# A recommender tower: pairs over 39 fields with stacked float32r squares, a late load of W2 and its unsplit fields among the rounds

## The chip, the cores and the metric

The kernel runs on one core of one Trainium2 chip. The metric is the device time of one execution in microseconds (us), lower is better. Engines are called PE (TensorE), DVE (VectorE), ACT (ScalarE), POOL (GpSimd) and SP (SyncE, which here only issues DMAs).

## The reference

For 512 rows, 39 ids each pick a 16-wide row from a table (`e`, 512 x 39 x 16). Three cross layers follow, and then a three-layer perceptron. Cut to what matters:

```python
x0 = xk = e                                   # [B, 39, 16]
for W in (f0, f1, f2):                        # (39*39, 128), (128*39, 128), (128*39, 128)
    z = jnp.einsum('bfd,bgd->bfgd', x0, xk).reshape(b, f * g, d)
    cur = jnp.einsum('bpd,pm->bmd', z, W)
    outs.append(cur)
    xk = cur
z = jnp.sum(jnp.concatenate(outs, axis=1), axis=-1)          # [512, 384]
h = jnp.concatenate([z, dense_ctx], axis=1)                  # [512, 400]
h = jnp.maximum(h @ W_top1 + b_top1, 0.0)                    # 512 wide
h = jnp.maximum(h @ W_top2 + b_top2, 0.0)                    # 256 wide
y = h @ W_top3
```

## The kernel before, in words

The 512 x 16 columns (row, dimension) are cut into 16 chunks of 512 columns, a chunk into 4 tiles of 128. One body handles one chunk `c`; bodies 1 to 14 are one hardware loop, 0 and 15 are written out. In every engine's body, `(k, g)` means tile `k`, field group `g` of 10 (groups of four fields, the last of three), and the tables at the top of the file say at which `(k, g)` an extra step stands. Each engine runs its own instructions in order.

- **Layer 1 (X1).** The layer is symmetric in its two inputs, so only pairs of fields with a cyclic distance of 0 to 20 are formed, on 40 fields (one is padding). `rot` holds, for each of `ZT` = 7 steps `z`, the fields shifted by 3z, 3z+1, 3z+2 (42 x 3 = 126 partitions). `form_pairs` (DVE, L636) multiplies `rot[z]` with the copy of the unshifted fields that ACT keeps in PSUM (`SPREAD`, `keep_spread`, L492), and `weigh_pairs` (PE, L784) contracts the product with `w0[z]` in plain float32 into the bank X1. In body `c` these steps are done for chunk `c + 1`, at `PAIRS_AT` and `WEIGH_AT`.
- **Layer 2 (Y).** X1 is split into a high float32r part `x1h` (ACT) and a rest `x1l` (DVE), w1 likewise, and each group of fields takes three float32r matmuls (L844 to L846) into one of five banks Y. ACT (groups 0, 2, 4, 6; L533) and DVE (the others; L680) multiply by the field's value and sum; POOL adds the parts up (L404 to L430) to `x2`.
- **g_part (L805)** turns a tile's `x2` by a diagonal matrix into MISC, and ACT stores it in `G` (L503), the moving side of layer 3.
- **Loads.** POOL gathers the rows for later chunks by indirect DMA (10 per chunk, `GATHERS_AT`). When the last has landed, SP writes them to a DRAM scratch (`store_x0`, five DMAs, L294 and L298), waits for these, and loads `spread`, the seven `rot` and `x0c` (`load_x0`, L318 to L330). DVE needs the first two `rot` at (0, 3).
- **Layer 3 and the rest.** Behind the loop PE does the parts of the first dense layer that do not need layer 3 (`first_layer`, L823; four of them stand in body 15 by `LAYER_AT`), then five rounds of eight fields (the last of seven): ACT makes the high half of w2 and G (L599, L603), DVE the low half (L751, L755), PE three float32r matmuls per field (L937 to L939). Then `out2` leaves PSUM (L761), and the rest of the perceptron follows (L823, L954, L958, L960, L770).

## Time and profile before

| | |
|---|---|
| median of 3 runs | 654.13 us (653.99 to 654.28) |
| the profiled execution | 654.47 us, of which its span is 652.6 us |
| PE busy | 637.0 us (98%) |
| DVE busy | 527.6 us (81%) |
| POOL busy | 483.6 us (74%) |
| ACT busy | 428.8 us (66%) |
| granted PE clock | 0.997 of full speed |

The span runs from the first to the last instruction; the execution's own time is 1.9 us more. PE is busy nearly throughout, so what counts is where PE spends or waits. A matmul's end in the trace is modelled, so the distance from one start to the next says what it costs on PE, not its duration. The first 36 us are the start of chunk 0; then a body takes some 35.6 us.

### The profile page before, as it was taken

Reading aid. Unit: us, or ns where it says so; the run is one execution under the profiler, and the core shown is the slowest. Engines: PE = TensorE matmul, PEld = TensorE weight load, DVE = VectorE, ACT = ScalarE, POOL = GpSimd, SP = SyncE. Lnnn points to the kernel's source line nnn. Section 1 sums busy time; section 2 is a strip of 40 time slices with the busy share of each in tenths; the row PEclk is TensorE's granted clock in tenths of the full one; section 3 lists DMA queues with packets and bytes.
Section 4 is the critical chain, followed back from the end, with each engine's and each line's share of the span. In section 5 each row is a group of like instructions: output and inputs, shape, how many; then the busy total and the mean of one; then the engine's idle time right before and its main releaser. Section 6 shows DMA issues by size and latency. Waiting matters only on the chain.

```text
span 652.6 us, 13185 instructions
## 1 busy us (share of the span) xinstructions
PE 637.0 (98%) x2611; PEld 473.0 (72%) x2611; DVE 527.6 (81%) x1684; ACT 428.8 (66%) x1358; POOL 483.6 (74%) x502
## 2 busy tenths in 40 slices
PE   6899999999999999999999999999999999998998
PEld 6676777777777777777777787777777777876673
DVE  3777979897888878897979888887879898876892
ACT  2655766667766667676677776676666667774871
POOL 6787887878797888888887888879887865656000
PEclk9899999999999999999999999999999999999999
DMA  6464304040402113040404031220404040100000
GB/s 211 130 172 176 102 15 133 3 143 2 139 8 90 56 48 98 13 134 12 134 3 143 3 111 35 78 67 13 134 12 134 3 142 0 58 28 2 0 0 0
DMA packets 32588, 45.44 MB, mean 70 GB/s; under 512 B 7444, under 2 KB 15688, under 8 KB 32318
## 3 DMA queue, kind: packets, MB, share of 16 engines
q1 hardware_dynamic: 27422, 43.97, 20.8%
q0 software_dynamic: 5152, 1.32, 2.5%
q8 instruction: 5, 0.08, 0.0%
q14 instruction: 9, 0.07, 0.0%
HBM read 42.68 MB, written 2.58 MB: 69 GB/s over the span
## 4 chain that ended last, share of the span: by engine, by line
PE 89%; DMA 3%; DVE 2%; POOL 2%; SPq 2%; issue 1%; ACT 1%; ACTq 0%; DVEq 0%; POOLq 0%
PE Y L844 21%; PE Y L845 21%; PE Y L846 21%; PE X L784 14%; PE MISC L805 5%; POOL emb L389 2%; DMA rot<-x_scratch 1%; PE Y L823 1%; PE Y L954 1%; PE Y L937 1%; SPq L323 1%; PE Y L939 1%; PE Y L938 1%; DVE accd L680 1%; PE MISC L794 1%
## 5 line engine op out<-in xcount | busy, mean ns | idle before, releaser
L680 DVE SCALAR_TENSOR_TENSOR accd<-Y,x0t,accd 128x128 f32<-128x128 f32 x1216 | 335.1, 342 | 55.0 <-PE Y L846 53.7
L533 ACT ACTIVATE prod<-Y,x0t 128x128 f32<-128x128 f32 x1024 | 290.8, 376 | 60.5 <-PE Y L846 58.0
L844 PE MATMUL Y<-w1h,x1h 128*128 128x512 f32 (+1 forms) x640 | 296.8, 464 | 2.0 <-DVE x1l L739 2.0
L845 PE MATMUL Y<-w1l,x1h 128*128 128x512 f32 (+1 forms) x640 | 248.1, 388 | 0.0
L846 PE MATMUL Y<-w1h,x1l 128*128 128x512 f32 (+1 forms) x640 | 246.7, 385 | 0.0
L383 POOL DMA_INDIRECT emb<-in_tables,rows_now x140 | 134.1, 958 | 34.3 <-issue 22.3
L844 PEld LDWEIGHTS Y<-w1h,x1h 128*128 128x128 f32 x640 | 120.5, 188 | 48.1 <-DVE accd L680 10.9
L845 PEld LDWEIGHTS Y<-w1l,x1h 128*128 128x128 f32 x640 | 120.8, 189 | 43.6 <-issue 19.2
L846 PEld LDWEIGHTS Y<-w1h,x1l 128*128 128x128 f32 x640 | 120.6, 188 | 24.1
L784 PE MATMUL X<-pairs,w 126*128 126x512 f32 (+1 forms) x224 | 113.0, 588 | 2.3 <-DVE pairs L636 2.1
L404 POOL TENSOR_TENSOR sum<-prod 128x512 f32<-128x512 f32 x64 | 82.7, 1292 | 28.0 <-ACT prod L533 27.1
L418 POOL TENSOR_TENSOR sum<-sum,accd 128x512 f32<-128x512 f32 x64 | 82.9, 1296 | 26.9 <-DVE accd L680 25.8
L503 ACT COPY G<-MISC 128x320 f32 (+1 forms) x64 | 47.5, 743 | 83.7 <-PE MISC L805 82.7
L680 DVE SCALAR_TENSOR_TENSOR accd<-Y,x0t,prod 128x128 f32<-128x128 f32 x256 | 71.9, 343 | 32.3 <-ACT prod L533 23.1
L411 POOL TENSOR_TENSOR sum<-sum,prod 128x512 f32<-128x512 f32 x64 | 82.5, 1288 | 8.7 <-POOL rows_now L379 2.8
L636 DVE TENSOR_TENSOR pairs<-rot,SPREAD 126x512 f32<-126x512 f32 (+1 forms) x112 | 74.4, 668 | 2.8 <-DMA rot<-x_scratch 2.8
L423 POOL TENSOR_TENSOR sum<-sum 128x256 f32<-128x256 f32 x64 | 47.0, 734 | 5.0
L784 PEld LDWEIGHTS X<-pairs,w 126*128 126x128 f32 x224 | 41.4, 189 | 12.1 <-DVE pairs L636 5.1
L483 ACT ACTIVATE diag<-x0t,mask 32x156 f32<-32x156 f32 x128 | 46.9, 412 | 0.8
L805 PE MATMUL MISC<-diag,x 128*128 128x320 f32 x128 | 44.9, 432 | 0.0
L499 ACT CAST x1h<-X 128x384 fp32r<-128x384 f32 (+1 forms) x30 | 11.2, 373 | 37.4 <-DVE out L647 20.8
L805 PEld LDWEIGHTS MISC<-diag,x 128*128 128x128 f32 x128 | 23.7, 189 | 14.5 <-issue 14.1
(105 smaller groups left out, 326.0 us busy)
## 6 DMA issues: line engine op xcount, KB each, us to landing
rot<-x_scratch SPq DMA_DIRECT2D x105, 252.0 KB
spread<-x_scratch SPq DMA_DIRECT2D x15, 252.0 KB
w<-in_w SPq DMA_DIRECT2D x1, 2496.0 KB, 11.5
emb<-in_tables,rows_now POOLq DMA_INDIRECT x140
x_scratch<-emb SPq DMA_DIRECT2D x42, 50.0 KB
rot<-x_scratch SPq DMA_DIRECT2D x7, 189.0 KB
x0c<-x_scratch SPq DMA_DIRECT2D x15, 78.0 KB
G<-in_w SPq DMA_DIRECT2D x1, 1024.0 KB, 4.9
```

The costliest lines, as they stand in the source:

```text
L383: nc.gpsimd.indirect_dma_start(out=to[:, i, :], out_offset=None, in_=args["tables"], in_offset=bass.IndirectOffsetOnAxis(ap=rows[:, i:i + ...
L404: nc.gpsimd.tensor_tensor(sum4[:, :], prod[:, par, 1, :], prod[:, par, 2, :], ALU.add).then_inc(pool_step, 1)
L411: nc.gpsimd.tensor_tensor(sum4[:, :], sum4[:, :], prod[:, par, 3, :], ALU.add).then_inc(pool_step, 1)
L418: nc.gpsimd.tensor_tensor(sum4[:, :], sum4[:, :], accd[:, par, :, :].rearrange("p a m -> p (a m)"), ALU.add).then_inc(pool_step, 1)
L533: done = nc.scalar.activation(prod[:, par, a, i * M:(i + 1) * M], Y[(k * NG + g) % NY][:, i * M:(i + 1) * M], ACT.Copy, scale=x0t[:, k, f: ...
L636: nc.vector.tensor_tensor(pairs[0:rows, z % NZ, cols], rot[0:rows, z, cols], SPREAD[0:rows, cols], ALU.mult).then_inc(pairs_ready, 1)
L680: nc.vector.scalar_tensor_tensor(out=acc, in0=src, scalar=x0t[:, k, f:f + 1], in1=other, op0=ALU.mult, op1=ALU.add).then_inc(acc_step, 1)
L784: nc.tensor.matmul(X1[:, cols], w0[0:rows, z, :], pairs[0:rows, z % NZ, cols], start=(z == 0), stop=(z == ZT - 1)).then_inc(pairs_used, 1)
L805: nc.tensor.matmul(MISC[:, 0:FP * TB], x2[:, k % 2, :], diag[:, k, :, :].rearrange("p b f -> p (b f)"), start=True, stop=True).then_inc(g_ ...
L844: nc.tensor.matmul(out_y, x1h[:, here], w1h[:, cols], start=True, stop=False)
L845: nc.tensor.matmul(out_y, x1h[:, here], w1l[:, cols], start=False, stop=False)
L846: nc.tensor.matmul(out_y, x1l[:, here], w1h[:, cols], start=False, stop=True).then_inc(y_done, 1)
```

## The change

Layer 1. Pairs now run over the 39 real fields. Squares (a field with itself) are taken out of the pairs: the shifts 1 to 20 for the first 32 fields fill five full steps of 128 partitions, the shifts 1 to 18 for the last seven fields make a sixth step of 126, with a spread of its own (`spread_high`), which stays in SBUF. The squares take a step of their own: three copies of the 39 fields are loaded under each other, DVE squares them (117 partitions), ACT makes the float32r high part of all 117, DVE overwrites the first copy with the low part, and one float32r matmul contracts 117 rows with a stack of high and low halves of their weights. In chunk 0 the squares are one plain float32 matmul.

```diff
-REST_LOADS = ZT - FIRST_LOADS - MID_LOADS
-PAIRS_AT = {(0, 3): 0, (0, 5): 1, (0, 8): 2, (1, 1): 3, (1, 5): 4, (1, 7): 5, (1, 9): 6}
-WEIGH_AT = {(0, 7): 0, (0, 9): 1, (1, 2): 2, (1, 5): 3, (1, 9): 4, (2, 2): 5, (2, 5): 6}
+REST_LOADS = ZT - FIRST_LOADS - MID_LOADS + 1
+PAIRS_AT = {(0, 3): 0, (0, 5): 1, (0, 8): 2, (1, 1): 3, (1, 5): 4, (1, 7): 5}
+WEIGH_AT = {(0, 7): 0, (0, 9): 1, (1, 2): 2, (1, 5): 3, (1, 9): 4, (2, 2): 5}
+SQUARES_AT, SQUARES_HIGH_AT, SQUARES_LOW_AT, WEIGH_SQUARES_AT = (1, 9), (2, 1), (2, 5), (2, 8)
+            def high_squares(c):                      # ACT
+                act.wait_ge(squares_ready, c)
+                act.wait_ge(squares_used, c)
+                nc.scalar.copy(sq_halves[0:SQ_ROWS, :], squares[0:SQ_ROWS, :]).then_inc(squares_high, 1)
+            def form_squares(c, first=False):         # DVE
+                dve.wait_ge(x0c_in, c * (16 * SQ_COPIES) + 16)
...
+                nc.vector.tensor_tensor(squares[0:rows, cols], x0_copies[0:rows, cols], x0_copies[0:rows, cols],
+                                        ALU.mult).then_inc(first_squares if first else squares_ready, 1)
+            def low_squares(c):                       # DVE
+                dve.wait_ge(squares_high, c)
+                nc.vector.tensor_tensor(sq_halves[SQ_LOW, :], squares[SQ_LOW, :], sq_halves[SQ_LOW, :].bitcast(fp32),
+                                        ALU.subtract).then_inc(squares_low, 1)
+            def weigh_squares(c):                     # PE
+                pe.wait_ge(squares_low, c)
+                pe.wait_ge(w0_low, 1)
+                nc.tensor.matmul(X1[:, :], w0_halves[0:SQ_ROWS, :], sq_halves[0:SQ_ROWS, :],
+                                 start=False, stop=True).then_inc(squares_used, 1)
```

The next pieces are from PE's order in the loop body, tile 2, behind group 5 (the last Y matmul of the group stands first). Before:

```order
L846 MATMUL Y<-w1h,x1l 128x512
L779 REGISTER_ALU
L784 MATMUL X<-pairs,w 128x512
L816 ISA
L844 MATMUL Y<-w1h,x1h 128x512
L845 MATMUL Y<-w1l,x1h 128x512
```

Of the changed kernel, the same tile behind group 8:

```order
L957 MATMUL Y<-w1h,x1l 128x512
L889 MATMUL X<-sq_halves,w_halves 128x512
L929 REGISTER_ALU
L955 MATMUL Y<-w1h,x1h 128x384
L956 MATMUL Y<-w1l,x1h 128x384
```

The seventh plain float32 matmul on `pairs` is gone, and one on `sq_halves` stands three groups later, ahead of the last group of the tile.

Loads. `rot`, the spreads and the copies of x0 now lie in the memory of `w2`. So w2 (2496 KB) is loaded no longer at the start, but when the last chunk's pairs, squares and transposes are done. The store has a sixth DMA, and its wait now includes the squares of the chunk before; the copies of x0 are three loads.

```diff
+                few = F - full * FPS
+                sp.dma_start(bass.AP(tensor=scratch_t, offset=full * FPS * CHUNK + GS * GPC * D,
+                                     ap=[[FPS * CHUNK, 1], [CHUNK, few], [1, SPARE * D]]),
+                             where[GROWS + full:128, 0:few * SPARE, :].rearrange("j (f i) d -> j f (i d)", f=few)
+                             ).then_inc(scratch_in, 16)
...
-            sp.dma_start(w2[:, :, :].rearrange("p f m -> p (f m)"), args["w2"]).then_inc(w2_in, 16)
...
+            sp.wait_ge(pairs_ready, NCH * ZT)
+            sp.wait_ge(squares_ready, NCH - 1)
...
+            sp.wait_ge(xt_done, NCH)
+            sp.dma_start(w2[:, :, :].rearrange("p f m -> p (f m)"), args["w2"]).then_inc(w2_in, 16)
             sp.wait_ge(pairs_used, NCH * ZT)
```

SP's order in the loop, before (`rot`, `spread`, `x0c` are tiles of their own):

```order
L294 DMA x_scratch<-emb 40x2x160 x3
L298 DMA x_scratch<-emb 40x1x32 x2
L312 ISA
L315 ISA
L318 DMA spread<-x_scratch 126x1x512
L323 DMA rot<-x_scratch 126x1x512 x7
L330 DMA x0c<-x_scratch 39x512
```

Of the changed kernel (`w` is the memory of `w2`, which now holds them all):

```order
L322 DMA x_scratch<-emb 39x2x160 x3
L327 DMA x_scratch<-emb 35x1x32
L327 DMA x_scratch<-emb 40x1x32
L332 DMA x_scratch<-emb 4x1x32
L346 ISA
L356 ISA
L359 DMA w<-x_scratch 128x1x512
L363 DMA w<-x_scratch 128x1x512 x5
L368 DMA w<-x_scratch 126x1x512
L371 DMA w<-x_scratch 126x1x512
L352 DMA w<-x_scratch 39x512 x3
```

One store more stands ahead of the loads, the big loads are eight as before, and two small ones more stand at the end.

Behind the loop. Two parts of the first dense layer leave body 15 and stand behind it, and the last turn of `x2` moves ahead of the fourth part there. Four rounds of eight split fields remain; fields 32 to 38 are taken unsplit, as plain float32 matmuls, two ahead of each of the first three rounds and one ahead of the last. At the end `out2`, the matmuls on it, the second half of h2 and y are done in two halves of 256 columns.

```diff
-LAYER_AT = {(1, 3): (0, 0), (1, 5): (1, 0), (1, 7): (0, 1), (1, 8): (1, 1)}
+LAYER_AT = {(1, 3): (0, 0), (1, 7): (1, 0)}
...
+            first_layer(0, 1)
+            first_layer(1, 1)
             pe.wait_ge(prod_ready, NT * AG)
             pe.wait_ge(acc_step, NT * DF)
             first_layer(0, 2)
             first_layer(1, 2)
             first_layer(0, 3)
+            g_part(NT - 1, NCH - 1, TPC - 1)
             first_layer(1, 3)
-            g_part(NT - 1, NCH - 1, TPC - 1)
             pe.wait_ge(g_stored, NT)
...
+            def weigh_plain(r):
+                for f in range(PLAIN_FIRST[r], PLAIN_FIRST[r + 1]):
+                    nc.tensor.matmul(OUT2P[:, :], w2[:, f, :], G[:, f, :], start=(f == SPLIT_FIELDS), stop=False)
...
+            for i, half in enumerate(halves):
+                pe.wait_ge(out2_ready, i + 1)
+                for m in range(H1 // 128):
+                    done = nc.tensor.matmul(H1P[m][:, half], wt1[:, 2, m * 128:(m + 1) * 128], out2[:, half],
+                                            start=False, stop=(i == 1))
```

PE's order right behind the last group of body 15, before:

```order
L846 MATMUL Y<-w1h,x1l 128x384
L805 MATMUL MISC<-diag,x 128x320
L823 MATMUL Y<-out,rot 128x512
L823 MATMUL Y<-rot 128x512
L823 MATMUL Y<-out,rot 128x512
L823 MATMUL Y<-rot 128x512
L805 MATMUL MISC<-diag,x 128x320
L823 MATMUL X<-G,rot 128x512
```

Of the changed kernel:

```order
L957 MATMUL Y<-w1h,x1l 128x384
L916 MATMUL MISC<-diag,x 128x320
L934 MATMUL SPREAD<-out,pairs 128x512
L934 MATMUL SPREAD<-dense,pairs 128x512
L934 MATMUL Y<-out,pairs 128x512
L934 MATMUL Y<-dense,pairs 128x512
L934 MATMUL Y<-out,pairs 128x512
L916 MATMUL MISC<-diag,x 128x320
L934 MATMUL Y<-dense,pairs 128x512
L934 MATMUL X<-G,pairs 128x512
```

Two matmuls into SPREAD now stand ahead of the first one that needs the last banks Y freed, and one into Y stands between the last turn and the first that reads its stored result.

## Rows read from the trace of the kernel before

**Rows 1.** The page: busy us of each engine, and the issue of w2 (us to landing).

```profile
PE 637.0 (98%) x2611; PEld 473.0 (72%) x2611; DVE 527.6 (81%) x1684; ACT 428.8 (66%) x1358; POOL 483.6 (74%) x502
...
w<-in_w SPq DMA_DIRECT2D x1, 2496.0 KB, 11.5
```

**Rows 2.** Windows of body length: stretch, its us, busy us (instructions) of each engine.

```profile
356.70:392.29 35.59, 35.59 (x148) 26.79 (x147) 30.33 (x104) 24.61 (x83) 30.08 (x32) 1.00 0.23 64
427.86:463.69 35.83, 35.56 (x147) 26.45 (x146) 30.03 (x102) 24.52 (x83) 29.50 (x32) 1.00 0.17 46
```

**Rows 3.** Chain of waits, tile 2 of a loop body: start us, us, what.

```profile
375.03 0.86 PE X L784 x2
...
377.73 0.23 PE Y L846
377.96 0.17 PE Y L844
```

**Rows 4.** Timeline of DVE, the same tile: start us, us, what, [idle before <-releaser].

```profile
375.16 1.13 DVE L680 SCALAR_TENSOR_TENSOR accd<-Y,x0t,accd 128x128 f32<-128x128 f32 x4 [0.23 <-PE Y L846]
377.41 2.94 DVE L680 SCALAR_TENSOR_TENSOR accd<-Y,x0t,accd 128x128 f32<-128x128 f32 x11 [1.13 <-PE Y L846]
```

**Rows 5.** Timeline of DVE and POOL near 20 us, and POOL later.

```profile
17.89 3.56 DVE L701 TENSOR_TENSOR w1l<-G,w1h 128x512 fp32r<-128x512 f32 x6
20.96 1.32 POOL L383 DMA_INDIRECT emb_b<-in_tables,rows_b  x1 [0.30 <-issue]
22.58 0.95 POOL L383 DMA_INDIRECT emb_b<-in_tables,rows_b  x1 [0.31 <-issue]
...
370.47 1.30 POOL L411 TENSOR_TENSOR sum<-sum,prod 128x512 f32<-128x512 f32 x1
375.70 0.96 POOL L383 DMA_INDIRECT emb<-in_tables,rows_now  x1
```

**Rows 6.** Timeline of SP, a typical chunk's last stores and first load, and the late chunk's.

```profile
380.82 1.43 SPq L298 DMA_DIRECT2D x_scratch<-emb  x2
383.47 0.82 SPq L318 DMA_DIRECT2D spread<-x_scratch  x1
...
456.85 0.82 SPq L318 DMA_DIRECT2D spread<-x_scratch  x1
```

**Rows 7.** Timeline of DVE, first pairs of a typical and of the late chunk; POOL ahead of it.

```profile
391.11 0.67 DVE L636 TENSOR_TENSOR pairs<-rot,SPREAD 126x512 f32<-126x512 f32 x1
462.86 0.69 DVE L636 TENSOR_TENSOR pairs<-rot,SPREAD 126x512 f32<-126x512 f32 x1 [0.52 <-DMA rot<-x_scratch]
432.58 0.94 POOL L383 DMA_INDIRECT emb<-in_tables,rows_now  x1 [3.10 <-issue]
```

**Rows 8.** Timeline of PE: the first dense part in body 15.

```profile
575.17 1.02 PE L823 MATMUL X<-out,rot 128*128 128x512 f32 x2
```

**Rows 9.** Timeline of PE behind the loop.

```profile
599.12 1.10 PE L823 MATMUL Y<-out,rot 128*128 128x512 f32 x2 [1.38 <-DVE accd L680]
604.11 1.12 PE L823 MATMUL X<-G,rot 128*128 128x512 f32 x2 [0.78 <-ACT G L503]
```

**Rows 10.** Timeline of DVE and PE in the rounds over fields.

```profile
611.45 0.69 DVE L751 TENSOR_TENSOR x1l<-w,x1h 128x512 fp32r<-128x512 f32 x1 [0.41 <-ACT x1h L599]
617.61 0.69 DVE L751 TENSOR_TENSOR x1l<-w,x1h 128x512 fp32r<-128x512 f32 x1
...
608.11 0.39 PE L939 MATMUL Y<-w1l,x1h 128*128 128x512 f32 x1
...
612.87 0.39 PE L939 MATMUL Y<-w1l,w1h 128*128 128x512 f32 x1
...
636.80 0.40 PE L939 MATMUL Y<-w1l,w1h 128*128 128x512 f32 x1
```

**Rows 11.** Timeline of DVE, an operation of 256 columns and the copy of out2.

```profile
36.54 0.42 DVE L717 TENSOR_TENSOR x1l<-X,x1h 128x256 fp32r<-128x256 f32 x1 [0.44 <-ACT x1h L570]
...
637.24 0.69 DVE L761 COPY sum<-Y 128x512 f32<-128x512 f32 x1 [1.91 <-PE Y L939]
```

More of the change, by code:

```diff
@@ L128, in tower_kernel @@
         w2 = sb("w2", [128, F, M])
-        x0c = sb("x0c", [F, CHUNK])
-        spread = sb("spread", [ZMAX, CHUNK])
-        rot = sb("rot", [128, ZT, CHUNK])
+        dense = sb("dense", [128, CHUNK])
+        wt2 = sb("wt2", [128, H1 // 128, H2])
         pairs = sb("pairs", [128, NZ, CHUNK])
+        squares = sb("squares", [128, CHUNK])
+        sq_halves = sb("sq_halves", [128, CHUNK], f32r)
+        w0_halves = sb("w0_halves", [128, M], f32r)
         x1h = sb("x1h", [128, CHUNK], f32r)
@@ L274, in rounds @@
                 body(r, ROUND)
-            body(ROUNDS - 1, LAST_ROUND, last=True)
+            body(ROUNDS - 1, ROUND, last=True)
         def group_cols(g):
@@ new lines, in store_x0 @@
+                full = F // FPS
+                for copy, rows in ((0, full), (1, SROWS)):
+                    sp.dma_start(bass.AP(tensor=scratch_t, offset=copy * F * CHUNK + GS * GPC * D,
+                                         ap=[[FPS * CHUNK, rows], [CHUNK, FPS], [1, SPARE * D]]),
+                                 where[GROWS:GROWS + rows, 0:GPC, :].rearrange("j (f i) d -> j f (i d)", f=FPS)
+                                 ).then_inc(scratch_in, 16)
+                few = F - full * FPS
@@ L313, in load_x0, with load_copies @@
                 lo = TILE if before is None else 0
+                n = CHUNK - lo
+                def load_copies():
+                    for copy in range(1 if before is None else SQ_COPIES):
+                        sp.dma_start(x0_copies[copy * F:(copy + 1) * F, lo:CHUNK],
+                                     scratch[0:F, lo:CHUNK]).then_inc(x0c_in, 16)
                 if before is not None:
@@ L538, in body @@
                             keep_spread(c + 1)
+                        if (k, a) == (SQUARES_HIGH_FIRST if first else SQUARES_HIGH_AT) and not last:
+                            high_squares(c + 1)
+                        if first and (k, a) == W0_HIGH_AT:
+                            act.wait_ge(w0_ready, 1)
+                            nc.scalar.copy(w0_halves[0:SQ_ROWS, :], w0[0:SQ_ROWS, ZT, :]).then_inc(w0_high, 1)
                         if a == 1 and k == 0 and not first:
@@ L856, in body @@
                             weigh_pairs(c + 1, weigh_at[k, g])
+                        if (k, g) == (WEIGH_SQUARES_FIRST if first else WEIGH_SQUARES_AT) and not last:
+                            weigh_squares(c + 1)
                         if (k, g) == TURN_AT and not last:
@@ L906, in _ @@
             pe.wait_ge(w0_ready, 1)
+            pe.wait_ge(head_squares, 1)
+            nc.tensor.matmul(X1[:, 0:TILE], w0[0:F, ZT, :], pairs[0:F, 2, TILE:2 * TILE], start=True, stop=False)
             for z in range(ZT):
```

289 lines of the change are left out of this document (177 added, 112 removed).

## The prediction, made before the changed kernel ran

> **What bounds the kernel now.** I read the page first: PE is busy 637.0 of 652.6 us [rows 1]. Then the windows, one per loop body: in a typical body of 35.59 us PE has no idle time at all, while DVE is busy 30.3 and POOL 30.1 us [rows 2]. So in bodies 1 to 14 a PE instruction that goes away gives back its whole slot, as long as no other engine turns into the bound. The chain of waits gives the slots: a plain float32 matmul of 512 columns takes 0.86 us, a float32r one 0.23 us [rows 3]. Last I read the timelines for the places at which PE does wait: behind the loop (1.38 and 0.78 us, [rows 9]) and in the rounds (below).
>
> **Layer 1 in the loop.** Each of the 14 loop bodies loses one plain matmul (0.86) and gains one float32r matmul. The trace has no float32r matmul of 117 rows; the bounds are the slot of a 128-row float32r one (0.23) and that of a plain one (0.86). I take 0.23, to which it is nearest in type and columns. Saved: 14 x 0.63 = **8.8 us**.
>
> Is it ready in time? In the trace the group behind which the squares will stand ends where 377.96 stands now; without the seventh plain matmul (0.86) that is 377.10 [rows 3]. DVE takes group 5 at 375.16; an operation costs it 0.26 us, as seven more make 2.94 out of 1.13 [rows 4], so after four of them `low_squares` starts at 376.2. At the price of a 512-wide operation (0.67, [rows 7]) it ends at 376.9. PE may start some 0.1 us later: the slack is 0.1 us, the tightest place of the change. Behind it DVE now has 1.13 us of idle time [rows 4], so DVE itself is not delayed. What is queued behind PE's wait is group 9 of the tile and all that follows, so each lateness here is paid in full, 14 times. I put 0.04 us per body on it, **-0.6 us**, with bounds of 0 and 0.4 per body (rival B).
>
> DVE swaps a pair product for squares of the same width and adds one 512-wide operation, 0.6 to 0.7 us in 5.3 us of idle time per body. ACT adds one copy of 512 columns (some 0.6 us in 11 us idle). Both are hidden.
>
> **Two SBUF inputs.** The pair product read `SPREAD` from PSUM; the sixth step, the squares and their low part read both inputs from SBUF. The only rows in which DVE does that while POOL works are at the start: six such operations take 3.56 us, 0.58 from start to start, undisturbed; the gather beside them takes 1.32 against 0.95 us just after [rows 5]. So I price them as nothing on DVE, and up to 0.4 us on a POOL instruction that they meet. The Trainium skill ("SBUF — State Buffer", section "Who interferes with whom") goes further: a DVE instruction with two SBUF inputs and a GpSimd instruction that reads SBUF exclude each other, and the one that comes first holds the port for its whole length. Those rows agree for POOL; no row here shows DVE kept waiting. By that rule the squares at (1, 9) would at worst wait for POOL's sum, until 371.77, and end by 372.5, well ahead of group 5 at 375.16; the low part would meet a gather, which is rival B.
>
> **The loads.** In the typical chunk the loads begin at 383.47, and DVE wants the first pairs at 391.11. In the late chunk, in which a gather of POOL stood still for 3.10 us, the loads begin at 456.85 and the pairs start at 462.86, straight upon the landing: 6.01 us from load to pairs [rows 6, 7]. So the typical chunk has 391.11 - 383.47 - 6.01 = 1.6 us of slack, and this is the least of the typical ones I read. The change eats from it: one more store (0.7, as each of the two in 1.43 us, [rows 6]), a body shorter by 0.63 between gather and pairs, and up to 0.4 for POOL: 1.7 us together, just what there is: I take it as hidden in most chunks, with 0.1 us of DVE's waiting at the first pairs in some, which PE's four free banks take. A late chunk, which now costs PE 0.24 us (35.83 against 35.59, [rows 2]), would cost up to 1.5. That is inside the range, not in the sum.
>
> **Body 0.** There too a plain matmul turns into a float32r one (0.63), but the stores wait for the squares of chunk 0 and have one DMA more, and the three copies of x0 are wanted at (2, 3), soon after their landing. w2 no longer shares the DMA engines there. Bounds: +0.6 and -1.0 us; I take **+0.3**. The rest of chunk 0 has the same count of loads, products and matmuls as before: nothing. The head trades one turn for a second spread: nothing, it lies beside POOL's gathers.
>
> **w2 late.** It is issued behind the transposes at (3, 3) of body 14, two tiles ahead of the first dense part at (1, 3) of body 15 (575.17, [rows 8]): some 15 us, at a quarter of a body less its plain matmuls for a tile. W_top's loads (1.3 MB, half of w2) queue behind it, and that part waits for them all. At w2's 11.5 us to landing [rows 1] and half as much again it is 17 us: 2 us of stall. But those 11.5 us contained the tail of 2 MB of other loads issued just ahead. Bounds 0 and 2; I take 0.
>
> **Behind the loop.** Two plain matmuls (1.72 us) move from body 15 into the wait of 1.38 us, and one (0.86) into the wait of 0.78 [rows 9]. Both waits are filled: **2.2 us**.
>
> **Rounds.** DVE takes 6.16 us per round of eight fields (611.45 to 617.61). On PE 21 matmuls start in 4.76 us when nothing is late (608.11 to 612.87), 0.227 each, so 24 take 5.44: DVE sets the pace now. From the third matmul to the last, the 117th, PE takes 28.69 us (608.11 to 636.80), 114 x 0.227 = 25.9 of it work: 2.8 us of waits [rows 10]. After, seven fields cost 7 x 0.86 = 6.0 instead of 21 x 0.227 = 4.8, and a round with two plain matmuls is 7.2 us on PE, more than DVE's 6.16, so the waits vanish: 2.8 - 1.2 = **1.6 us** saved. If a third of the waits remained, 0.7.
>
> **Halves.** The copy of `out2` takes 0.69, one of 256 columns 0.42, and PE follows at once [rows 11]: 0.27 saved, and as much on the copy of y at the end: **0.5 us**.
>
> **Sum.** 8.8 - 0.6 + 0.3 + 2.2 + 1.6 + 0.5 = 12.8 us. The profiled execution took 654.47 (span 652.6, the rest lies outside and stays), so it would be 641.7; the runs' median, 654.13, is 0.3 below that execution, so **641.4 us**.
>
> **Rivals.**
> A, the forecast: 640.2 to 643.5, chance 0.62. The lower end is with no waits at (2, 8) and 0.6 in body 0; the upper with 2 us for w2 or a late chunk.
>
> B, the low part of the squares is late at (2, 8), by its own length or since it is kept from SBUF until POOL's gather of 375.70 ends [rows 5]: 376.66 instead of 376.21, so 0.45 later, 0.4 past the slack, 14 x 0.4 = 5.6 us less the 0.6 already counted: 5.0 more, 646.3. For it: 0.1 us of slack. Against it: the undisturbed 0.58 us. Chance 0.14.
>
> C, the loads are late in each body: if the loss is 2.2 instead of 1.7 us, DVE waits some 0.5 us at (0, 3) and PE half of it (0.24 for 0.52 in the late chunk, [rows 2, 7]), 14 x 0.25 = 3.5: 645. If it is 2.7, 14 x 0.6 = 8.4: 650. Chance 0.12.
>
> D, several of the terms come out at their better bound (body 0 at 0.6, nothing lost at (2, 8), both waits behind the loop longer than the modelled ends show): 639.5 to 640.2. Chance 0.07.
>
> E, the other side, slower than before: the load path becomes the period. The gathers of a chunk are tied to POOL's sums of the tile ahead, so a lateness comes back in each body. It decides from 14 x 1.0 us of stall on PE, that is, the first `rot` some 3.1 us later than now against my 1.7. Chance 0.02, and 0.03 for everything that ends in between, near no change.
>
> **Range.** 639.8 to 646.0 holds A, most of D, half of B and of C. A difference of 0.2% (1.3 us) is about what a measurement of this kernel can tell from none. Faster 0.96, the same 0.02, slower 0.02.
>
> **What would show it.** In the windows a loop body of 34.95 to 35.0 us with PE busy throughout; more than 35.1 says B or C, and the waits say which: PE at the `sq_halves` matmul on DVE (B), DVE at `pairs` on the DMA (C). The chain should hold no `accd` wait behind the loop, and PE no wait in the rounds. PE idle at the first dense part of body 15 would be w2. The prediction is wrong if the 117-row matmul takes a plain one's slot (then the 8.8 us are gone), or if DVE's two-SBUF operations last visibly over 0.7 us.

## The result, and the profile after

The changed kernel takes 648.84 us (median of 4 runs, 647.80 to 649.21), the kernel before 654.20 beside it: a ratio of 0.991 (95%: 0.990 to 0.992), 5.4 us less. The forecast was 12.8 us less, 641.4, with a range of 639.8 to 646.0. So the sign was right and the size wrong.

The page of the changed kernel: span, busy us of each engine and w2's issue (us to landing), for [rows 1].

```profile
span 647.4 us, 13181 instructions
...
PE 631.8 (98%) x2601; PEld 471.1 (73%) x2601; DVE 545.2 (84%) x1698; ACT 432.5 (67%) x1369; POOL 491.5 (76%) x502
...
w<-in_w SPq DMA_DIRECT2D x1, 2496.0 KB, 8.7
```

Windows from the first X matmul of a chunk to that of the next: stretch, its us, busy us (instructions) of PE, PEld, DVE, ACT, POOL, granted clock, DMA share, GB/s, for [rows 2].

```profile
109.55:144.68 35.13, 35.13 (x146) 26.51 (x146) 31.81 (x104) 25.12 (x84) 30.40 (x32) 1.00 0.26 72
...
425.70:462.91 37.21, 35.84 (x146) 26.10 (x146) 31.15 (x103) 24.62 (x83) 29.93 (x30) 1.00 0.19 55
462.91:498.75 35.84, 35.38 (x146) 26.47 (x146) 31.80 (x104) 26.25 (x88) 32.13 (x33) 1.00 0.29 85
```

An even body is 35.10 to 35.13 us and not 34.95 to 35.0; DVE is busy 1.5 us more in it than in [rows 2], and one operation more (0.67 us) is only part of that. Then two bodies of 37.21 and 35.84 us stand out. Between the same starts (first X matmul to first X matmul) the kernel before has 36.00 and 35.69 there; the 35.83 of [rows 2] begins 0.17 us behind such a start, so the forecast's 0.24 us for a late chunk is 0.42.

Between these starts the span splits into three parts (us, span against span). The first two columns are read off the timelines of PE, the third is made of the terms of the forecast. In span the miss is 7.7 us; between the medians, which the forecast names, it is 7.4.

| | before | after | forecast | off by |
|---|---|---|---|---|
| start to the first X matmul of chunk 2 | 71.92 | 74.40 | -0.3 | +2.8 |
| the 13 bodies from there to 534.96 / 533.95 | 463.04 | 459.55 | -7.7 | +4.2 |
| from there to the end | 117.64 | 113.45 | -4.9 | +0.7 |

The waits of PE in the whole span, the longest groups: for whom, us in total, times, the longest.

```profile
PE X L882 <- DVE pairs L704: 2.9, 4, 1.0
PE MISC L905 <- DMA w<-x_scratch: 1.9, 1, 1.9
PE X L889 <- DVE sq_halves L720: 1.2, 3, 0.5
PE MISC L916 <- POOL x L481: 1.0, 1, 1.0
```

Tile 2 of a loop body, DVE, POOL and PE, for [rows 3] and [rows 4]: start us, us, what. L704 with `pairs<-w` alone is step 6, L714 the squares, L720 their low part, L889 their matmul.

```profile
367.40 2.31 DVE L704 TENSOR_TENSOR pairs<-w 126x512 f32<-126x512 f32 x1
...
371.45 0.67 DVE L714 TENSOR_TENSOR squares<-w 117x512 f32<-117x512 f32 x1
...
375.15 0.67 DVE L720 TENSOR_TENSOR sq_halves<-squares,sq_halves 39x512 fp32r<-39x512 f32 x1
...
367.86 1.29 POOL L455 TENSOR_TENSOR sum<-prod 128x512 f32<-128x512 f32 x1
369.23 1.63 POOL L462 TENSOR_TENSOR sum<-sum,prod 128x512 f32<-128x512 f32 x1
...
375.49 0.39 PE L957 MATMUL Y<-w1h,x1l 128*128 128x512 f32 x1
375.88 0.50 PE L889 MATMUL X<-sq_halves,w_halves 117*128 117x512 f32 x1
376.22 0.34 PE L955 MATMUL Y<-w1h,x1h 128*128 128x384 f32 x1
```

This body is one of the longer ones (35.24 us). Step 6 takes 2.31 us in it and 1.77 in most bodies, where a product with `SPREAD` takes 0.68. It ends at 369.71, 0.56 us after POOL's first sum (369.15), which is about the 0.58 that such an operation takes undisturbed ([rows 5]); and POOL's next sum takes 1.63 us instead of 1.29. The slot of a matmul is the distance from its start to the next one's. That of the squares' matmul is 0.34 us (376.22 - 375.88), 0.11 over a float32r slot; in this body the slot ahead of it is 0.16 too long as well, in most bodies 0.02.

POOL near 430 us, for the last line of [rows 7], PE behind it, and DVE's first pairs a body later and its low part in the last body.

```profile
431.71 0.94 POOL L434 DMA_INDIRECT emb<-in_tables,rows_now  x1 [4.22 <-issue]
...
439.71 0.81 PE L916 MATMUL MISC<-diag,x 128*128 128x320 f32 x2 [1.02 <-POOL x L481]
...
497.93 0.69 DVE L704 TENSOR_TENSOR pairs<-w,SPREAD 128x512 f32<-128x512 f32 x1 [0.65 <-DMA w<-x_scratch]
...
553.64 1.24 DVE L720 TENSOR_TENSOR sq_halves<-squares,sq_halves 39x512 fp32r<-39x512 f32 x1
```

Body 0, SP and PE: the stores of chunk 1 begin at 35.66 us (33.57 before), its loads (L359) at 40.17 (37.44 before), and PE waits three times. The last line is the window from 26 to 30 us (columns as above): the granted clock fell there to 0.65, behind a wait of 1.89 us for a load (the second line of the waits). The trace of before has such a stretch too, 0.77 and 0.80 at 16 to 24 us, behind a wait of 1.98 us.

```profile
35.66 1.17 SPq L322 DMA_DIRECT2D x_scratch<-emb_b  x3
...
40.17 0.57 SPq L359 DMA_DIRECT2D w<-x_scratch  x1
...
46.92 1.13 PE L882 MATMUL X<-pairs,w 128*128 128x512 f32 x2 [0.93 <-DVE pairs L704]
...
58.59 1.13 PE L882 MATMUL X<-pairs,w 126*128 126x512 f32 x2 [1.03 <-DVE pairs L704]
60.26 0.50 PE L889 MATMUL X<-sq_halves,w_halves 117*128 117x512 f32 x1 [0.54 <-DVE sq_halves L720]
...
26.00:30.00 4.00, 3.48 (x19) 3.43 (x20) 1.58 (x5) 2.97 (x9) 2.86 (x4) 0.65 0.85 247
```

### The profile page after: what moved, and what is told of

It is laid out like the page before. It is cut to its first block, busy times and chain, and to the rows that moved or that the text cites. A ratio compares the mean times of both kernels' runs of the same rounds, so it can differ in the third digit from the quotient of the medians.

```text
span 647.4 us, 13181 instructions
## 1 busy us (share of the span) xinstructions
PE 631.8 (98%) x2601; PEld 471.1 (73%) x2601; DVE 545.2 (84%) x1698; ACT 432.5 (67%) x1369; POOL 491.5 (76%) x502
## 4 chain that ended last, share of the span: by engine, by line
PE 82%; POOL 5%; DMA 4%; issue 3%; SPq 2%; DVE 2%; ACT 1%; DVEq 0%; POOLq 0%; ACTq 0%
PE Y L955 19%; PE Y L957 19%; PE Y L956 19%; PE X L882 11%; PE MISC L916 5%; DMA w<-x_scratch 2%; POOL emb L440 2%; PE Y L1062 1%; PE Y L1060 1%; PE Y L1061 1%; PE Y L1084 1%; POOL emb L434 1%; PE Y L1050 1%; DVE accd L766 1%; POOL sum L469 1%
## 5 line engine op out<-in xcount | busy, mean ns | idle before, releaser
L955 PE MATMUL Y<-w1h,x1h 128*128 128x512 f32 (+1 forms) x640 | 289.4, 452 | 0.5 <-DVE accd L766 0.3
L434 POOL DMA_INDIRECT emb<-in_tables,rows_now x140 | 135.8, 970 | 35.4 <-issue 24.0
L882 PE MATMUL X<-pairs,w 128*128 128x512 f32 (+1 forms) x192 | 96.8, 589 | 2.9 <-DVE pairs L704 2.9
L462 POOL TENSOR_TENSOR sum<-sum,prod 128x512 f32<-128x512 f32 x64 | 87.4, 1365 | 7.9 <-POOL rows_now L430 2.8
L704 DVE TENSOR_TENSOR pairs<-w,SPREAD 128x512 f32<-128x512 f32 (+1 forms) x80 | 53.3, 668 | 5.5 <-DMA w<-x_scratch 5.1
L882 PEld LDWEIGHTS X<-pairs,w 128*128 128x128 f32 x192 | 35.2, 190 | 11.3 <-DVE pairs L704 4.0
```

What stands on the lines that cost most here:

```text
L434: nc.gpsimd.indirect_dma_start(out=to[:, i, :], out_offset=None, in_=args["tables"], in_offset=bass.IndirectOffsetOnAxis(ap=rows[:, i:i + ...
L462: nc.gpsimd.tensor_tensor(sum4[:, :], sum4[:, :], prod[:, par, 3, :], ALU.add).then_inc(pool_step, 1)
L704: nc.vector.tensor_tensor(pairs[0:rows, z % NZ, cols], rot[0:rows, z, cols], other[0:rows, cols], ALU.mult).then_inc(pairs_ready, 1)
L882: nc.tensor.matmul(X1[:, cols], w0[0:rows, z, :], pairs[0:rows, z % NZ, cols], start=(z == 0), stop=False).then_inc(pairs_used, 1)
L955: nc.tensor.matmul(out_y, x1h[:, here], w1h[:, cols], start=True, stop=False)
```

## The experiments

Three theories stood at first. Theory W: the place of the low part at (2, 5) is too late by itself. Theory P: VectorE's operations with two tensors in SBUF are kept waiting by GpSimd (the rule that the forecast weighed and put at nothing on DVE), and make the low part late. The third came with the trace: the gather that stands still ("the standstill" below) costs more than before. The even bodies are the many of nearly the same length; the longer ones behind the standstill aren't. Each trace shows one execution; a time is the median of several, and its ratio is to the kernel before, run beside it.

**The kernel before with such operations.** In the bodies from chunk 1 on, the pair products of steps 5 and 6 read `spread` in SBUF instead of the bank.

```diff
-                other = SPREAD
+                other = spread if z >= 5 and not first else SPREAD
```

> The kernel before, with one edit: the pair products 5 and 6 of each chunk (from chunk 1 on) read the spread fields from SBUF instead of their PSUM copy, so that they have two SBUF inputs, at the places (1, 7) and (1, 9) where the changed kernel has its own two such operations. Same values, same output. Theory P (a DVE operation with two SBUF inputs and a POOL sum exclude each other): the operation at (1, 7) takes 1.5 to 2.3 us instead of 0.68 in most bodies and some POOL sums 1.4 to 1.7 instead of 1.29; a body stays at 35.58 us, since PE wants the results 2.8 us later; total 654 to 655. Rival M (the long operations of the changed kernel come from the new place of its data, the memory that the DMAs write): 0.68 us as ever, total unchanged.

657.25 us, ratio 1.004 (1.003 to 1.005): 2.4 us slower. Groups of DVE by form, busy us and mean ns of one:

```profile
L637 DVE TENSOR_TENSOR pairs<-rot,SPREAD 126x512 f32<-126x512 f32 x75 | 50.8, 678 | 0.7 <-DMA rot<-x_scratch 0.7
L637 DVE TENSOR_TENSOR pairs<-rot,spread 126x512 f32<-126x512 f32 x30 | 35.5, 1183 | 0.0
```

The same product takes 1183 ns in the mean instead of 678 when both inputs lie in SBUF. Yet the even bodies stay at 35.58 us. The cost is paid in body 0 (27.81 instead of 26.79 us from the first X matmul of chunk 1 to that of chunk 2, with a new wait of PE of 1.03 us for such a product) and behind the standstill (+1.0, below). Theory P holds for the operations; the total of 654 to 655 that it expected was too low.

**Only the part behind the loop.** Layer 1 as before, the rounds and halves as after.

> The kernel before with only what the change does behind the loop (two dense parts out of body 15, the order of the last turn, four split rounds with seven plain fields among them, halves), W2 still loaded early. By my prediction the terms are 2.2 + 1.6 + 0.5 = 4.3 us, total 649.9. The change's own trace gives 4.0 to 4.2 for this stretch. If so, all that is missing lies ahead of it: the rest of the change is worth only 1.1 us. Rival: the tail needs the late W2 or a shorter chunk 15 and is worth under 3 us alone.

651.22 us, ratio 0.994 (0.993 to 0.996): 3.6 us less. That part of the forecast held. The trace is also a measure of chance: body 0 is the program of before, and yet the first X matmul of chunk 2 comes at 73.10 and not at 71.92.

**The low part two groups earlier.**

```diff
-SQUARES_AT, SQUARES_HIGH_AT, SQUARES_LOW_AT, WEIGH_SQUARES_AT = (1, 9), (2, 1), (2, 5), (2, 8)
+SQUARES_AT, SQUARES_HIGH_AT, SQUARES_LOW_AT, WEIGH_SQUARES_AT = (1, 9), (2, 1), (2, 3), (2, 8)
```

> The changed kernel with the low part of the squares at (2, 3) instead of (2, 5), nothing else. Theory W (PE waits 0.16 us per body at (2, 8) because the low part ends too late, whatever made DVE late): a loop body goes from 35.11 to 34.95 us, no wait of PE at the squares, total 2.2 us less, about 646.6. Rival: the wait is the price of the float32r matmul behind a plain one or of its weight load, and stays: total 648.8.

646.32 us, ratio 0.987 (0.985 to 0.989), against 0.991 for the changed kernel, as theory W expected. PE, tile 2:

```profile
373.72 0.39 PE L957 MATMUL Y<-w1h,x1l 128*128 128x512 f32 x1
373.95 0.40 PE L889 MATMUL X<-sq_halves,w_halves 117*128 117x512 f32 x1
374.18 0.34 PE L955 MATMUL Y<-w1h,x1h 128*128 128x384 f32 x1
```

The slot of the 117-row matmul is 0.23 us, and the even bodies are 34.97: the forecast's body.

**Step 6 from the bank.** ScalarE copies `spread_high` into `SPREAD` once the five other steps are made, and step 6, now at (1, 8) instead of (1, 7), reads it there; the low part stays at (2, 5).

```diff
+                nc.scalar.copy(SPREAD[0:ZROWS[ZLOW], :], spread_high[0:ZROWS[ZLOW], :]).then_inc(high_kept, 1)
...
-                    other = spread_high
+                    dve.wait_ge(high_kept, c)
+                    other = SPREAD
```

> The changed kernel; the sixth pair step reads its spread fields from PSUM: ACT copies them there at (1, 3) when the five others are done, and the step stands at (1, 8). One two-SBUF operation of three per body is gone. Theory P: that operation takes 0.68 us instead of up to 2.3, DVE reaches (2, 5) earlier, PE's wait at (2, 8) goes, and body 0 loses its 1.0 us wait at the sixth step: total 2 to 3.5 us less, 645.5 to 647. Theory W alone (0.1 us of slack by the place of the low part, no port): total as the changed kernel, 648.8, or 0.5 more for ACT's copy.

648.36 us, ratio 0.990 (0.988 to 0.992). DVE and PE, tile 2:

```profile
368.05 0.68 DVE L717 TENSOR_TENSOR pairs<-w,SPREAD 126x512 f32<-126x512 f32 x1
...
373.58 1.13 DVE L779 SCALAR_TENSOR_TENSOR accd<-Y,x0t,accd 128x128 f32<-128x128 f32 x4 [0.23 <-PE Y L970]
374.63 0.67 DVE L733 TENSOR_TENSOR sq_halves<-squares,sq_halves 39x512 fp32r<-39x512 f32 x1
...
375.35 0.50 PE L902 MATMUL X<-sq_halves,w_halves 117*128 117x512 f32 x1
375.69 0.34 PE L968 MATMUL Y<-w1h,x1h 128*128 128x384 f32 x1
```

Step 6 takes 0.68 us, DVE waits for PE ahead of group 5, so nothing holds it up, and the low part still ends at 375.30, just ahead of PE's turn (375.11 + 0.23). The slot is 0.34, 0.11 too long, and the body 35.11. P fell for the even bodies; W stands. P stays for two others: in the body behind the standstill and in the last one the low part itself meets a sum of POOL and takes 1.06 and 1.24 us instead of 0.67 in the changed kernel (446.69 and 553.64), and PE waits 0.24 and 0.43 us for it. With the low part at (2, 3) the last of these waits is gone, the other is not. In body 0 the wait of 1.03 us for step 6 went, but PE waited 1.41 instead of 0.93 for the first pairs of chunk 1, and the first X matmul of chunk 2 came at 74.02.

**The stores of chunk 1 freed from the squares**, with the low part at (2, 5) and at (2, 3):

```diff
-                    if type(before) is int:
-                        sp.wait_ge(first_squares, 1)
-                    else:
+                    if type(before) is not int:
                         sp.wait_ge(squares_ready, before)
...
+                    if type(before) is int:
+                        sp.wait_ge(first_squares, 1)
                     sp.wait_ge(xt_done, c)
                     load_copies()
```

> The changed kernel; only the stores of chunk 1 no longer wait for the squares of chunk 0. That wait moves down to just ahead of the three copies of x0 that overwrite what those squares read. Theory S (body 0 is long because the stores start late: 35.66 us instead of 33.57, and through them the loads, 40.17 instead of 37.44): stores begin at 33.5 to 33.8, the first X matmul of chunk 1 comes about 1.5 to 2 us earlier, start to the first X matmul of chunk 2 falls from 74.56 to 72.5 to 73, and the time by 1.5 to 2 us. Rival (body 0 is long because of the 1.97 us operation of step 6 against GpSimd and of the squares behind it at (2,8), 1.0 + 0.5 us of PE's waits): the loads come earlier and are simply waited for less, the time falls by under 0.6 us. Bodies 1 to 9 stay at 35.1 us in both.

> Low part at (2,3) and the stores of chunk 1 without the wait for the squares, together. If the two add up, by Theory S: 2.5 us for the place of the low part and 1.5 to 2 us for the stores below the changed kernel, so 644.3 to 644.8 on a chip where the kernel before takes 654.2. By the rival: 645.8 or more.

649.31 us, 0.992 (0.990 to 0.994), and 647.86, 0.989 (0.988 to 0.991): nothing gained, as the rivals had it. The stores did begin at 33.41 and 33.97 and the loads at 38.34 and 38.48. Windows of 4 us in the first of the two (columns as above) show the clock of the profiled execution:

```profile
30.00:34.00 4.00, 2.96 (x9) 1.46 (x9) 2.15 (x5) 0.12 (x1) 3.52 (x4) 1.00 0.40 110
34.00:38.00 4.00, 3.01 (x6) 0.80 (x4) 2.57 (x2) 0.00 (x0) 3.52 (x5) 0.71 0.18 42
38.00:42.00 4.00, 4.00 (x16) 3.61 (x16) 1.31 (x3) 0.64 (x2) 2.92 (x4) 0.50 0.57 164
```

TensorE is granted its lower level of 1.2 GHz from some 36 to 42 us, behind waits of 2.3 and 1.0 us for the pairs of chunk 0. The squares' matmul of chunk 1 comes at 62.25 instead of 60.26. The Trainium skill ("TensorE: Matmul & The Clock Gate", section "Part 1: The HAM clock gate (the "warmup" mystery)") has TensorE run at its lower level once it has been idle. The trace agrees in part: waits stand ahead of the fall, but PE was never idle for long (busy 1.74, 2.96 and 3.01 of the 4 us in 26 to 30, 30 to 34 and 34 to 38), and the kernel with the low part at (2, 3) kept its full clock with 2.67, 2.26 and 3.09. And the clock doesn't explain the missing gain: three more executions of the same kernel, with a mean granted clock of 1.0, took 649.18, 649.31 and 649.31 us (the profiled one 650.69). So early stores are worth nothing that these runs can tell.

**No operation with two tensors in SBUF from chunk 2 on.** The low part at (2, 3), step 6 as above, and the squares by ScalarE, into the same bank:

```diff
+                nc.scalar.activation(SPREAD[0:SQ_ROWS, :], x0_copies[0:SQ_ROWS, :], ACT.Square
+                                     ).then_inc(squares_ready, 1)
```

> The kernel with the low part at (2,3), and from chunk 2 on no VectorE operation that reads two tensors in SBUF: ScalarE copies spread_high into the PSUM bank SPREAD for step 6, and ScalarE (Square) squares the three copies into the same bank behind it, so that the high part and the low part read PSUM. Theory P2 (the price of the exclusion between such operations and GpSimd's sums is paid where GpSimd is behind, that is after the 135th gather): bodies 1 to 9 stay at 34.96, but bodies 10 to 13 take 141.5 to 142 us instead of 143.2, so 1.2 to 1.8 us less than with the low part at (2,3) alone, that is 2 us more than nothing over 4 bodies of 34.97. Rival (the standstill costs what it costs since GpSimd has only some 2 us of idle time in a body of 35 us): bodies 10 to 13 stay at 143 us, time the same within 0.4 us.

645.90 us, ratio 0.988 (0.985 to 0.991): by the time it can't be told from the kernel with the low part at (2, 3) alone. In the traces the even bodies are 34.97, and the three bodies from the standstill on take 106.73 us against 108.18: 1.5 us, as theory P2 expected. But the gather also stood still for 4.26 us here and for 4.97 there, so up to 0.7 of the 1.5 may be that.

**Four more gathers**, unused, two in tile 2 of body 0 and two of body 1 (POOL's body 1 is written ahead of its loop for it), and **the same loop without them**, both with the low part at (2, 3):

```diff
-            body(0, first=True)
-            with pool.Fori(1, NCH - 3) as c:
+            body(0, first=True, extra=(0, 1))
+            body(1, extra=(2, 3))
+            with pool.Fori(2, NCH - 3) as c:
```

> The kernel with the low part at (2,3), and four more gathers of rows that nobody uses, two in tile 2 of body 0 and two in tile 2 of body 1, where GpSimd has 2.8 us of idle time. Theory N (the long standstill belongs to the 135th gather in order, whatever it fetches and whenever it runs): it moves four gathers up in the program, to the last gather of tile 1, ahead of tile 2, which has no gathers; 2.8 us of it lie in idle time, and bodies 10 to 13 take 141 to 142 us instead of 143.2. The extra gathers cost body 0 up to 1 us. Time 0 to 1.5 us less than with the low part at (2,3) alone. Rival (the standstill belongs to a time, some 425 us into the program, or to the rows fetched): it stays at the last gather of tile 3, now the 139th, at about 430 us.

> The kernel with the low part at (2,3); only GpSimd's loop is written with its first pass ahead of it, as in the kernel with four more gathers, and no gather is added. The long standstill moved there from the 135th gather (body 10, 427 to 432 us) to the 159th of 165 (body 12, 496 to 501 us), two bodies later. Theory L (it belongs to GpSimd's loop, by its passes: the tenth pass): one body later, at the 145th gather, some 462 to 467 us. Theory Q (it belongs to the gathers' count or what they write, and four more, or their place, shift it): at the 135th, as before. If it is neither, the rule stays open. The time: body for body as with the low part at (2,3), 646.3 or so.

647.61 us, 0.990 (0.988 to 0.993), with four more, and 648.96, 0.991 (0.988 to 0.993), with the loop alone, where 646.3 was expected. With four more, the standstill is at the 159th of 165 gathers, in body 12; with the loop alone it is at the 135th (at 434.08 us), as in every other kernel of 161 gathers. POOL with four more:

```profile
500.84 0.94 POOL L437 DMA_INDIRECT emb<-in_tables,rows_now  x1 [5.21 <-issue]
```

So it belongs neither to a time nor to a count of 135 nor to the loop's passes. With four more, it was at neither of the two places expected; the loop alone left it where theory Q had it. So it depends on the gathers made ahead of it, by a rule that stays open. The second kernel had the fallen clock too (0.84 and 0.50 at 34 to 42 us), without free stores, so these aren't needed for it. It differs from run to run: the four executions of this one kernel have a mean clock of 0.992, 0.995, 1.0 and 0.992.

**The squares of chunk 0 by ScalarE**, in the changed kernel:

```diff
+                nc.scalar.activation(squares[0:F, TILE:CHUNK], x0_copies[0:F, TILE:CHUNK], ACT.Square
+                                     ).then_inc(first_squares, 1)
...
-                            form_squares(0, first=True)
```

> The changed kernel; only the squares of chunk 0 are made by ScalarE (Square), which is idle there (0.53 us busy of 30 to 34), ahead of the pairs and not by VectorE behind them, where they took 1.62 us beside a sum of GpSimd. The stores of chunk 1, which wait for them, are then free as well. Theory B0 (body 0 is long because of those squares: 1.6 us in the chain ahead of the last X matmul, and the stores 2 us late behind them): the last X matmul of chunk 0 comes 1.3 to 1.6 us earlier (34.3 instead of 35.64 against the same loads), the stores begin at 33.5, the first X matmul of chunk 2 at about 72.8 to 73.3 instead of 74.56, and the time falls by 1.2 to 1.8 us. Rival (a later wait, for the pairs of chunk 1, takes it over): under 0.5 us.

648.66 us, 0.992 (0.990 to 0.994): no gain that can be told in the time. In the one trace the first X matmul of chunk 2 comes at 73.40 instead of 74.40 (73.75 with the low part at (2, 3), whose body 0 is the changed kernel's), and PE waits 1.31 us for step 6 at 57.59: the rival is nearer.

**Dummy matmuls of 128 columns ahead of each X matmul of chunk 0**: four with the free stores and the low part at (2, 3); then four, and one, in the kernel without two-SBUF operations, with ScalarE's squares of chunk 0.

```diff
                             for z in range(ZT):
+                                warm(Y[0], FILL)
                                 weigh_pairs(0, z, first=True)
```

> The kernel with the low part at (2,3) and the stores free of the squares' wait, and four dummy matmuls of 128 columns ahead of each X matmul of chunk 0, so that TensorE isn't idle while it waits for the pairs. Theory C (that kernel lost what the early stores gave to the clock: granted 0.78 at 34 to 38 and 0.50 at 38 to 42 us, behind a stretch with 2.3 us of idle time in 26 to 30 and 1.2 in 30 to 34): the granted clock stays at 1.0 from 34 us on, the squares' matmul of chunk 1 comes at 58.5 to 59.5 instead of 62.66, and the time falls by 2.5 to 3.5 us, to 644 to 645. Rival (the clock falls anyway, or the fill delays X): 647 to 648.

> All that has paid in one kernel: low part at (2,3), no VectorE operation with two tensors in SBUF from chunk 2 on (ScalarE's copy and Square into SPREAD), ScalarE's squares of chunk 0, and the dummy matmuls between the X matmuls of chunk 0. If the parts add up: 2.5 us for the place, 1.5 for the bodies behind the standstill, 1.2 to 1.8 for body 0, below the 648.8 of the changed kernel: 643 to 643.8. If body 0's part is taken over by another wait: 644.8 to 645.3.

> The kernel with everything that has paid, with one dummy matmul ahead of each X matmul of chunk 0 instead of four. Four took 0.89 us ahead of each of six pairs and made the last X matmul of chunk 0 come at 38.1 to 40.0 us instead of 34.8 to 36.6. Theory F (the fill was too long, and without it body 0 is 2 to 3 us shorter as long as the clock holds): last X matmul of chunk 0 at 35 to 36, squares' matmul of chunk 1 at 58.5 to 59.5, time 642.5 to 643.8. Rival (one is too few, the clock falls): as with four, 645.5 or so.

In this order: 648.04 us, 0.990 (0.987 to 0.992); 645.86, 0.986 (0.985 to 0.988); 644.94, 0.986 (0.984 to 0.987). Four hold the clock at 1.00 from 34 us on, but take 0.89 us ahead of a pair product's matmul, and the last X matmul of chunk 0 comes at 38.1 and 40.0; one leaves it at 35.6. The expected times were missed by 1 to 4 us. The standstill still costs 4.2, 1.9 and 1.2 us in these three.

**Six extra gathers**, two each in tile 2 of bodies 0, 1 and 2, in the kernel with the low part at (2, 3), in the kernel before and in the changed kernel, with a tile of 384 bytes in each partition for what they fetch:

> The kernel with the low part at (2,3), with six extra gathers, two each in tile 2 of bodies 0, 1 and 2. Theory N2 (the standstill moved 24 gathers on when four were added, so with six it lies beyond the last gather, or moves elsewhere by the same unknown rule): if there is none, bodies 10 to 13 take 34.97 each, 3.3 us less than with the low part at (2,3) alone, less about 1 us for the extra gathers in bodies 0 to 2: 644 to 644.5 where the kernel before takes 654.4. If one stands elsewhere ahead of body 12, the time is 646 to 647.5.

> The kernel before, with the same six extra gathers. If the standstill is gone: bodies 10 to 13 fall from 142.83 to 142.3, less than 0.6 us, and the extra gathers cost up to 1 us: 654 to 655.2, the same within 0.2%. By the rival, that the standstill costs the kernel before as much as the changed one: 651 to 652.

> The changed kernel, with the same six extra gathers. If the standstill is gone: bodies 10 to 13 take 4 x 35.11 = 140.4 instead of 143.4, 2.5 to 3 us less, and the extra gathers cost up to 1 us: 646.5 to 647.5 where the kernel before takes 654.4. By the rival (the standstill isn't what makes those bodies long): 648.8 or more.

In this order: 649.65 us, 0.995 (0.993 to 0.997); 660.57, 1.010 (1.008 to 1.012); 651.54, 0.996 (0.994 to 0.997). No gather stands still in any of them, but all three are slower than expected: an even body takes 35.32, 35.98 and 35.39 us instead of 34.97, 35.58 and 35.11. PE in the first of them, by form, mean ns of one (391 without the six):

```profile
L971 PE MATMUL Y<-w1h,x1l 128*128 128x512 f32 x182 | 71.8, 395 | 0.0
```

**The same with a tile of 512 bytes**, in the kernel with everything and one dummy matmul, and in the changed kernel:

```diff
-        extra_rows = sb("extra_rows", [128, 6, D])
+        extra_rows = sb("extra_rows", [128, 8, D])
```

> The kernel with everything that has paid and one dummy matmul ahead of each X matmul of chunk 0, with six extra gathers in tile 2 of bodies 0 to 2 whose tile takes 512 bytes of each partition. Theory A (the 384 bytes shifted what lies behind them, and that made each matmul 3 ns longer): bodies at 34.97 again, no standstill, bodies 10 to 13 four times 34.97 instead of 141.0 in sum (1.2 us less), less up to 1 us for the extra gathers: 643.8 to 644.9 where the kernel before takes 654.4. Rival (the extra gathers or GpSimd's longer program make the matmuls longer): bodies at 35.3, 648 or more.

> The changed kernel with six extra gathers whose tile takes 512 bytes of each partition. Theory A: bodies 1 to 9 at 35.11 again (35.39 with 384 bytes); without the standstill bodies 10 to 13 in sum 140.5 to 141 instead of 143.4, less up to 1 us for the extra gathers: 646.3 to 647.5. If the standstill costs nothing there: 648.8 to 649.5. Rival of A: bodies at 35.39, 651.5.

644.05 us, **0.984 (0.982 to 0.985)**, and 648.93, 0.991 (0.989 to 0.993). The first beats both kernels: 10.6 us under the kernel before. Its window over the place of the standstill:

```profile
423.30:458.27 34.97, 34.97 (x147) 26.55 (x146) 30.18 (x103) 26.03 (x86) 30.02 (x32) 1.00 0.25 74
```

and the changed kernel's with the extra gathers:

```profile
428.45:463.55 35.10, 35.10 (x146) 26.47 (x146) 31.79 (x104) 25.18 (x84) 30.38 (x32) 1.00 0.25 73
```

The matmuls are back at 391 ns. In the changed kernel the size of the tile is all that differs, so it was the 384 bytes. But that kernel did not become faster in all, against its expectation of 646.3 to 647.5. In its trace bodies 2 to 4 are 2.2 us longer in sum (35.63, 36.47, 35.45), behind the extra gathers, and the clock fell to 0.59 and 0.55 at 34 to 42 us; its bodies from 428.45 on show what the standstill was worth.

The price of the standstill, as the three bodies from the first X matmul of chunk 12 to that of chunk 15 (425.70 to 533.95 in the changed kernel), over three even bodies of the same kernel. Each row is one trace:

| kernel | standstill us | three bodies | over even ones |
|---|---|---|---|
| before | 3.10 | 107.27 | 0.5 |
| before, two-SBUF steps | 3.27 | 108.27 | 1.5 |
| changed | 4.22 | 108.25 | 2.9 |
| changed, step 6 from the bank | 4.20 | 107.70 | 2.4 |
| low part at (2, 3) | 4.97 | 108.18 | 3.3 |
| the same, only the loop written otherwise | 5.58 | 108.97 | 4.1 |
| (2, 3), no two-SBUF from chunk 2 | 4.26 | 106.73 | 1.8 |
| that with everything, one dummy matmul | 3.85 | 106.07 | 1.2 |
| changed, six gathers (512) | none | 105.33 | 0.0 |

At about the same length (4.20 to 4.26 us) the price is 2.9, 2.4 and 1.8 us as the two-SBUF operations go. But single traces spread here too: the changed kernel with its stores freed and that with ScalarE's squares of chunk 0, whose later bodies have the same operations, stand still for 3.96 and 3.99 us and pay 2.4 and 2.3.

## Why the prediction was wrong, point by point

- **Layer 1 in the loop, 0.63 per matmul: right.** The 117-row matmul has a slot of 0.23 us, and with the low part in time the body is 34.97 (the forecast said 34.95 to 35.0).
- **"I put 0.04 us per body on it": wrong in size.** The slack at (2, 8) was put at 0.1 us; an end of the low part 0.04 us ahead of PE's turn, with nothing in DVE's way, still left the slot 0.11 too long. Why that is so was not taken apart. In the changed kernel it costs 0.13 us in an even body, twice that in one, and 0.7 in the last, 2.4 us in sum against the 0.6 forecast; moving the low part gave back 2.5. Rival B was right in its place, but not in its size (0.4 per body); its mechanism, a low part held up by POOL, shows only in the last body and behind the standstill.
- **"I price them as nothing on DVE, and up to 0.4 us on a POOL instruction": wrong for DVE, right for POOL.** Step 6 takes 1.54 us in the mean in the changed kernel, 0.68 from the bank, and a sum beside it 1.63 instead of 1.29. The Trainium skill ("SBUF — State Buffer", section "Who interferes with whom") has a VectorE instruction with two SBUF inputs and a GpSimd one that reads SBUF exclude each other: the trace agrees. That the one which comes first keeps the other waiting doesn't show in every row: step 6 starts at 367.40, the sum at 367.86, and step 6 is the one drawn out. The rows of the start (six operations undisturbed) had met a gather and no sum; they could not bear the price. And the forecast tried the rule on the squares and the low part alone, not on step 6 at (1, 7), which meets the sums in every body. In an even body DVE has the time for it. It counts in body 0 (1.0 us in the kernel before with such steps) and behind the standstill, 1.0 us there and 0.8 to 1.5 with the low part at (2, 3).
- **"A late chunk ... would cost up to 1.5. That is inside the range, not in the sum": wrong.** It is no chance: the same gather stands still in each of the kernels with 161 gathers. The forecast saw one such place in the trace of before and left it out of the sum. It costs 2.9 us after and 0.5 before, 2.4 us of the miss; the standstill itself is 1.1 us longer after (4.22 and 3.10). Most of it isn't paid through the loads, as rival C had it, but through POOL's own sums: in the body of 37.21 us PE waits for `x` (439.71), and POOL, busy 30.4 of 35.13 us, has to make up the time in a shorter body. In the next body, of 35.84, it is the loads: DVE waits 0.65 us for one ahead of the first pairs (497.93), and PE 0.46 for these.
- **Body 0, "I take +0.3": wrong,** and outside its bounds: 2.8 us by the two traces. The bounds priced the stores' wait and left out that the squares of chunk 0 stand beside a sum (1.62 us) and that step 6 does too (1.97, PE waits 1.03). How much each is worth stays open. Taking out one thing at a time brought nothing that the times can tell: the stores freed, step 6 from the bank, the squares by ScalarE; another wait came in its place. The traces spread as well: with the changed kernel's body 0 the first X matmul of chunk 2 comes at 74.40, 73.75 and, with a fallen clock, 77.04, with that of before at 71.92 and 73.10. Both traces compared have one stretch of fallen clock of about the same length. So 1 us or more of the 2.8 may be the chance of these two executions.
- **w2 late: right.** 8.7 us to landing, and no wait at the first dense part (574.29).
- **Behind the loop and in the rounds: right.** Neither wait of [rows 9] is left, a round is 7.2 us (609.89 to 617.10 on DVE), as forecast for PE, and that part by itself gave 3.6 us against 4.3 (4.4 in its trace).
- **Halves: right.** From the start of out2's copy to the end of the span it is 14.92 us (632.48 to 647.4) instead of 15.36 (637.24 to 652.6): 0.44 of the 0.5 forecast.

The three large terms make 7.0 of the 7.4 us: 2.8 for body 0, 1.8 for the low part (2.4 less the 0.6 forecast) and 2.4 for the standstill. The last two are shown by experiments that took them away; of the 2.8 the causes are in part open.

## What to carry to other kernels

A slack of 0.1 us by modelled ends is no slack: put the step earlier, or price a lateness in every body. A stall that shows once in a trace belongs in the sum, at the price that it has in the new, shorter period, where the engine that has to catch up has less room. When an input moves from PSUM to SBUF on VectorE, look which instructions of GpSimd lie beside it, not whether another such operation ran undisturbed. And before a difference of 1 us between two traces is explained, look how far two traces of the same program differ.

## What the runs showed of the hardware that was not expected

- One gather, the 135th of 161, waits 3.1 to 5.6 us for its issue in the trace of every kernel of 161; four more gathers moved it to the 159th, six took it away. The rule is open, and so is why it is longer in the changed kernels than in the kernel before.
- A tile of 384 bytes of each partition, put into the middle of the SBUF layout, made each float32r matmul over 512 columns 3 to 4 ns longer (391 to 395), 0.3 to 0.4 us in each body, in three kernels; 256 and 512 bytes did not. Which buffer's address matters wasn't tried.
- A load over SP's queue with 128 rows in 32 groups of 4 takes 0.57 to 0.64 us to issue. One with 126 rows takes 0.82 in 42 groups of 3 ([rows 6]) and 0.78 to 0.81 in 18 groups of 7 (changed kernel), so it goes by the rows here and not by the groups.
